# The second network's last layer computed token by token, with its gated units stationary, and added to the residual from PSUM

## The edit

The last layer swaps its operands. Before, the weights of an expert were stationary and the 512 gated tokens moved through, so that the result had features on the partitions. Now, for each of the four graphs, the 128 x 128 gated units are stationary and the weights move, so that the result has tokens on the partitions, as x has. The bias goes the same way, in four products per group, behind one product with zeros that opens the accumulation over the whole bank. ScalarE's copy and TensorE's four transposes of this layer are gone, and VectorE adds out_bank itself to the held x3. f1_add moves in VectorE's list from behind f0_lo7 to behind f0_lo1, and f0's first down piece now waits for it. Other waits follow from that.

```diff
@@ PE_ORDER @@
-    (4, "f1_down4"), (4, "f1_down5"), (2, "g1_project"), (4, "f1_turn"), (1, "f0_down0"),
+    (4, "f1_down4"), (4, "f1_down5"), (2, "g1_project"), (1, "f0_down0"),
@@ ACT_ORDER @@
-    (2, "g1_normed_t"), (3, "p1_exp_next"), (4, "f1_sum"), (3, "p1_exp_gap"), (2, "g1_values"),
+    (2, "g1_normed_t"), (3, "p1_exp_next"), (3, "p1_exp_gap"), (2, "g1_values"),
@@ DVE_ORDER @@
-    (3, "g1_apply"), (2, "f0_lo1"), (4, "p1_route0"), (4, "p1_route1"), (4, "p1_route2"),
+    (3, "g1_apply"), (2, "f0_lo1"), (5, "f1_add"), (4, "p1_route0"), (4, "p1_route1"), (4, "p1_route2"),
...
-    (3, "g1_scores"), (2, "f0_lo5"), (3, "g1_leaky"), (2, "f0_lo6"), (2, "f0_lo7"), (5, "f1_add"),
+    (3, "g1_scores"), (2, "f0_lo5"), (3, "g1_leaky"), (2, "f0_lo6"), (2, "f0_lo7"),
@@ ScalarE @@
-            def f1_tail(g):
-                act.wait_ge(f1["down_done"], nth(g, E1 - 1, E1))
-                earlier(act, f1["sum_flipped"], g)
-                nc.scalar.activation(f1["sum_t"][:, :], out_bank[:, :], ACT.Copy).then_inc(f1["sum_ready"], 1)
@@ VectorE @@
             def f1_tail(g):
-                dve.wait_ge(f1["sum_flipped"], g + 1)
+                dve.wait_ge(f1["down_done"], nth(g, E1 - 1, E1))
                 dve.wait_ge(x3_held_ready, g + 1)
                 if not isinstance(g, int) or g >= 1:
                     dve.wait_ge(x_out, 16 * g)
-                V.tensor_tensor(flat(x4), flat(x3_held), gate_bank[:, :], ALU.add).then_inc(f1["x_ready"], 1)
+                V.tensor_tensor(flat(x4), flat(x3_held), out_bank[:, :], ALU.add).then_inc(f1["x_ready"], 1)
@@ TensorE, f0_down @@
                     if c == 0:
-                        reached(pe, f1["sum_ready"], g, -F1_BEHIND)
+                        reached(pe, f1["x_ready"], g, -F1_BEHIND)
@@ TensorE, f0's turn @@
+            def f0_tail(g):
+                pe.wait_ge(f0["sum_ready"], g + 1)
+                reached(pe, f1["gated_ready"], g, -F1_BEHIND, E1 - 1, E1)
...
@@ TensorE, f1_mid @@
                         reached(pe, f0["x_ready"], g, F1_BEHIND - 1)
-                        if isinstance(g, int):
-                            earlier(pe, f1["x_ready"], g)
@@ TensorE, f1_down @@
                     if e == 0:
                         reached(pe, f0["sum_ready"], g, F1_BEHIND - 1)
-                        M(out_bank[:, :], bias16["b3_f1"][:, :], p1["spread"][:, :], start=True, stop=False)
+                        M(out_bank[:, :], ident16[:, :], zeros16[:, :], start=True, stop=False)
+                        for b in range(GB):
+                            M(per_graph(out_bank, b), per_graph(p1["spread"], b), bias16["b3_f1"][:, :],
+                              start=False, stop=False)
                     pe.wait_ge(f1["gated_ready"], nth(g, e, E1))
-                    M(out_bank[:, :], w3_full[:, columns(e)], f1["gated"][e % 2][:, :], start=False,
-                      stop=e == E1 - 1).then_inc(f1["down_done"], 1)
+                    for b in range(GB):
+                        last = M(per_graph(out_bank, b), per_graph(f1["gated"][e % 2], b),
+                                 w3_full[:, columns(e)], start=False, stop=e == E1 - 1 and b == GB - 1)
+                    last.then_inc(f1["down_done"], 1)
```

More of the change, by code:

```diff
@@ L123, in four_layer_kernel @@
         ones16 = sb("ones16", [KR, P], BF16)
+        zeros16 = sb("zeros16", [P, T], BF16)
         minus_half = sb("minus_half", [P, GB])
@@ L173, in four_layer_kernel @@
                 var_eps=sb(f"{k}_var_eps", [P, GB]), rstd=sb(f"{k}_rstd", [P, GB]),
-                normed=sb(f"{k}_normed", [P, GB, D]), centred=sb(f"{k}_centred", [P, GB, D]),
+                normed=sb(f"{k}_normed", [P, GB, D]),
+                centred=sb(f"{k}_centred", [P, GB, D]) if k in ("g0", "p0") else None,
                 **{s: sem(f"{k}_{s}") for s in ("stats_done", "var_ready", "eps_added", "rstd_ready", "centred_ready",
@@ L248, in four_layer_kernel @@
             gated=[sb(f"f1_gated_{i}", [P, T]) for i in range(2)],
-            sum_t=sb("f1_sum_t", [P, T]),
             **{s: sem(f"f1_{s}") for s in (
                 "up_done", "relu1_ready", "hi1_ready", "lo1_ready", "gate_done", "mid_done",
-                "relu2_ready", "gated_ready", "down_done",
-                "sum_ready", "sum_flipped", "x_ready")})
+                "relu2_ready", "gated_ready", "down_done", "x_ready")})
         first_in = sem("first_in")
@@ L388, in _ @@
             nc.gpsimd.memset(ones16[:, :], 1.0)
+            nc.gpsimd.memset(zeros16[:, :], 0.0)
             nc.gpsimd.memset(minus_half[:, :], -0.5)
@@ L706, in _ @@
                       "p1_hidden": p1_hidden, "p1_exps": p1_exps, "p1_exp_next": p1_exp_next,
-                      "p1_exp_gap": p1_exp_gap, "p1_spread": p1_spread, "t0_sum": f0_tail,
-                      "f1_sum": f1_tail}
+                      "p1_exp_gap": p1_exp_gap, "p1_spread": p1_spread, "t0_sum": f0_tail}
             for k in gnn:
@@ L1307, in f0_down @@
                 return piece
[L1309 to L1319, removed]
+            def f0_tail(g):
+                pe.wait_ge(f0["sum_ready"], g + 1)
+                reached(pe, f1["gated_ready"], g, -F1_BEHIND, E1 - 1, E1)
+                for b in range(GB):
+                    last = nc.tensor.transpose(per_graph(gate_bank, b), per_graph(f0["sum_t"], b),
+                                               ident[:, :])
+                last.then_inc(f0["sum_flipped"], 1)
             def f1_up(e):
@@ L1360, in _ @@
                       "p0_route": p0_route, "p0_turn": p0_spread, "p1_hide": p1_hidden,
-                      "p1_route": p1_route, "p1_turn": p1_spread, "t0_turn": tail(f0),
-                      "f1_turn": tail(f1)}
+                      "p1_route": p1_route, "p1_turn": p1_spread, "t0_turn": f0_tail}
             for k in gnn:
```

## What the kernel has to compute

```python
def _L1_ffn_ref(features, ...):
    rh = relu(features @ router_w1 + router_b1)
    expert_logits = softmax(rh @ router_w2 + router_b2)
    top_w, top_i = top_k(expert_logits, 2)
    routing_weights = softmax(top_w)
    h1 = relu(einsum('bsd,edh->bseh', features, expert_w1) + expert_b1)
    h2 = relu(einsum('bseh,ehf->bsef', h1, expert_w2) + expert_b2)
    expert_out = einsum('bsef,efo->bseo', h2, expert_w3) + expert_b3     # the last layer
    sel = take_along_axis(expert_out, top_i[:, :, :, None], axis=2)
    return sum(sel * routing_weights[..., None], axis=2)

x = x + _L0_gnn_ref(_layernorm(x), adj, ...)
x = x + _L0_ffn_ref(_layernorm(x), ...)
x = x + _L1_gnn_ref(_layernorm(x), adj, ...)
x = x + _L1_ffn_ref(_layernorm(x), ...)
```

## The kernel as it stood

| | before |
|---|---|
| time, median of 3 | 1518.82 us |
| profiled execution | 1516.46 us, span 1514.4 us |
| TensorE busy | 1346.3 us, 89% |
| VectorE busy | 1246.0 us, 82% |
| ScalarE busy | 936.5 us, 62% |
| GpSimd busy | 648.5 us, 43% |
| chain that ended last | PE 63%, DVE 21%, issue 9% |
| granted TensorE clock | 0.991 of full |

### One profiled run, no edit

The page is one execution under the profiler, slowest core; times in us unless marked ns, Lnnn a source line. Parts: engine busy times, 40 slices in busy tenths (PEclk is TensorE's granted clock), DMA queues, the critical chain, the costliest instruction groups (busy, mean ns, idle before and its releaser), DMA issues.

```text
span 1514.4 us, 27655 instructions
## 1 busy us (share of the span) xinstructions
PE 1346.3 (89%) x6820; PEld 954.6 (63%) x6820; DVE 1246.0 (82%) x3782; ACT 936.5 (62%) x2113; POOL 648.5 (43%) x977
## 2 busy tenths in 40 slices
PE   2588999999999999999999999999999999999876
PEld 1456666667666666666666666666666766666543
DVE  5568888888888888888888889888888988887653
ACT  1245666666666766666666666667666666666544
POOL 3445444445444444544444454444444443443120
PEclk9989999999999999999999999999999999999999
DMA  3100000000000000000000000000000000000000
GB/s 114 35 22 22 28 22 22 18 23 28 28 28 21 28 14 21 28 28 28 21 28 14 21 28 28 28 21 28 14 21 28 28 28 21 28 14 8 15 8 14
DMA packets 72399, 37.71 MB, mean 25 GB/s; under 512 B 3889, under 2 KB 71601, under 8 KB 72369
## 3 DMA queue, kind: packets, MB, share of 16 engines
q1 hardware_dynamic: 71360, 37.04, 8.2%
q10 hardware_dynamic: 1008, 0.33, 0.1%
HBM read 28.97 MB, written 8.39 MB: 25 GB/s over the span
## 4 chain that ended last, share of the span: by engine, by line
PE 63%; DVE 21%; issue 9%; ACT 3%; POOL 1%; DVEq 1%; SPq 1%; DMA 0%; ACTq 0%; POOLq 0%
PE out_bank L1354 8%; PE hid_bank L1091 7%; PE hid_bank L1093 7%; PE hid_bank L1092 7%; DVE f_lo L1022 6%; PE out_bank L1091 4%; PE out_bank L1093 4%; PE out_bank L1092 4%; DVE f_gated L1035 4%; PE hid_bank L1292 3%; PE value_bank L1187 3%; PE gate_bank L1341 2%; DVE g_scores L846 2%; PE value_bank L1233 2%; DVE x L885 2%
## 5 line engine op out<-in xcount | busy, mean ns | idle before, releaser
L693 ACT ACTIVATE f_relu<-hid_bank,b_f 128x512 f32<-128x512 f32 x192 | 132.3, 689 | 219.0 <-PE hid_bank L1093 218.9
L1091 PE MATMUL hid_bank<-p_hi,w_f_hi 128*128 128x512 f32 x448 | 230.6, 515 | 1.4 <-ACT p_spread L646 1.4
L655 ACT ACTIVATE f_hi<-hid_bank 128x512 fp32r<-128x512 f32 x256 | 153.3, 599 | 121.5 <-PE hid_bank L1093 93.8
L1035 DVE TENSOR_TENSOR f_gated<-f_relu,gate_bank 128x512 f32<-128x512 f32 x192 | 130.8, 681 | 118.5 <-PE out_bank L1354 107.7
L1022 DVE TENSOR_TENSOR f_lo<-f_relu,f_hi 128x512 fp32r<-128x512 f32 x192 | 211.5, 1102 | 10.1 <-ACT f_hi L682 9.6
L1354 PE MATMUL out_bank<-f_gated,w_full 128*128 128x512 f32 x384 | 193.7, 600 | 0.6 <-DVE f_gated L1035 0.6
L519 POOL TENSOR_TENSOR p_lo<-p_full,p_hi 128x512 fp32r<-128x512 f32 x64 | 81.9, 1280 | 243.6 <-ACT p_full L613 243.6
L1006 DVE SCALAR_TENSOR_TENSOR f_lo<-hid_bank,f_hi 128x512 fp32r<-128x512 f32 x256 | 171.9, 681 | 8.9 <-ACT f_hi L655 5.6
L1093 PE MATMUL hid_bank<-p_hi,w_f_lo 128*128 128x512 f32 x448 | 178.9, 399 | 0.0
L1092 PE MATMUL hid_bank<-p_lo,w_f_hi 128*128 128x512 f32 x448 | 177.8, 397 | 0.0
L671 ACT ACTIVATE f_relu<-hid_bank,b_f 128x512 f32<-128x512 f32 x192 | 132.3, 689 | 2.3 <-PE hid_bank L1093 1.7
(11 more groups left out here) (155 smaller groups left out, 3334.6 us busy)
## 6 DMA issues: line engine op xcount, KB each, us to landing
g_adj<-in_adj SPq DMA_DIRECT2D x64, 256.0 KB, 3.1
x<-in_x SPq DMA_DIRECT2D x32, 256.0 KB, 2.9
out_x<-x SPq DMA_DIRECT2D x32, 256.0 KB, 2.3
w_f_raw<-in_f_w SPq DMA_DIRECT2D x2, 512.0 KB, 6.0
w_f_raw<-in_f_w SPq DMA_DIRECT2D x2, 384.0 KB, 6.9
b_f_raw<-in_f_b SPq DMA_DIRECT2D x1, 512.0 KB, 3.4
pick_f<-in_gate_pick SPq DMA_DIRECT2D x1, 384.0 KB, 4.2
w_full<-in_f_w SPq DMA_DIRECT2D x1, 384.0 KB, 4.8
```

The costliest lines, as they stand in the source:

```text
L655: nc.scalar.activation(f0["hi"][c % 3][:, :], f0_bank[c][:, :], ACT.Relu)\
L693: nc.scalar.activation(f1["relu2"][e % 2][:, :], f1_mid_bank[e][:, :], ACT.Relu, bias=b2_f1[:, e:e + 1])\
L1035: V.tensor_tensor(f1["gated"][e % 2][:, :], f1["relu2"][e % 2][:, :], gate_bank[:, :], ALU.mult).then_inc(f1["gated_ready"], 1)
L1091: M(bank[:, :], hi[w][:, cols], x_hi[:, :], start=start, stop=False)
```

## Forecast, written ahead of the run

TensorE, almost never idle, and VectorE, handing it operands just in time, bound the steady part in turns. About 29 groups at 3.5 to 4.2 us give 102 to 122 us, middle 116, so 1635 us, 8 in 10 between 1595 and 1665.

## Measured

The edit cost 7.6% of the run time.

The changed kernel took 1633.14 us, the median of four runs (1632.29 to 1635.16), against 1518.62 us before on the same chip: a ratio of 1.0759, 95% interval 1.074 to 1.0778. It is 114.5 us slower.

What follows compares the result with a forecast made beforehand.

Steps and rivals of the forecast that it cites:

- the place of the add decides, and not the layer's form on TensorE: TensorE's change is nearly even: swap 0.03 us six times and zeros and bias 0.25 us, against 0.45 us back; f1_add's place decides.
- A standstill of some 3.5 us, 0.6 us for the add, and all behind it about 4.1 us later: VectorE, between f0_lo1 and the router's first step: waits 3.5 us for the last down, adds 0.6 us, delays the rest 4.1 us.
- The same 4.1 us for the copy of g_src_dst: In VectorE's list behind f1_add: the copy of g_src_dst, at 837.31 us before, also comes about 4.1 us later.
- That GpSimd's parts reach TensorE's transposes with no slack, so that TensorE is late by nearly the whole 4 us: GpSimd makes parts from the g_src_dst copy; TensorE transposes them at 839.95 us without slack, so is late by nearly 4 us.
- The way to TensorE: The delay passes from VectorE's copy of g_src_dst through GpSimd's parts to TensorE's transposes, nearly 4 us late.
- That TensorE would pay by waiting alone: TensorE, late by nearly 4 us a group, has next to no idle time to make it up.
- 29 groups at about 4 us: About 29 of 32 groups have f0 work beside the add; 3.5 to 4.2 us each gives 102 to 122 us.

## Looking back

### Why the prediction was right in its result, and where its steps missed

The main cause is the new place of f1_add in VectorE's list. It stands behind f0_lo1 and waits for the last down, while TensorE needs f0_lo1 for a product that it does before the last two downs; so VectorE must stand still, 3.7 us in every steady group (the 26 between the first add and the shorter groups at the end). With the add moved ten pieces later in the list and all else as changed, the kernel took 1527.87 us instead of 1633.14. With the wait alone put into the old kernel, it took 1585.05 us instead of 1517.12.

- **That the place of the add decides, and not the layer's form on TensorE,** was right. The downs take 1.80 us a pair in the chain, where they took 1.72; zeros and bias take 0.45 us instead of 0.23. That is 6 x 0.04 + 0.22 = 0.46 us more a group, and the transposes given back had taken 0.45 us. The prediction had 0.43 against 0.45. With the add moved, 10.8 us were left over 32 groups; how they divide between the layer and the 0.34 us of wait that remained is open.
- **A standstill of some 3.5 us, 0.6 us for the add, and all behind it about 4.1 us later** was right up to the router's first step: the standstill is 3.7 us, and the router's first step follows f0_lo1 4.39 us later than before.
- **The same 4.1 us for the copy of g_src_dst** missed: from f0_lo1 to this copy it was 5.05 us and is 8.59, which is 3.54 us more. The term left out is a routing step that had been held up. Before, this step of 24 elements per partition took 1.04 us, because GpSimd's sum of x ran beside it; now GpSimd's sum falls into the standstill, and the step takes 0.18 us.
- **That GpSimd's parts reach TensorE's transposes with no slack, so that TensorE is late by nearly the whole 4 us,** was wrong. Before, GpSimd's last part ended at 838.78 us (838.57 and 0.21), and TensorE took it up at 839.95 us, when it got to it; in the changed kernel it takes it up 0.06 us after its end. So about 1.1 us of the delay were swallowed there, and the transposes come 2.43 us later behind f0_lo1. A group at full clock became 46.85 - 44.02 = 2.83 us longer, not 4. Where the other 0.4 us lie is open.
- **The way to TensorE** was only one of two. The prediction had the copy of g_src_dst and GpSimd's parts. TensorE's wait came first at g1_project, 2.42 us, by a way that it did not see: the router's third step on VectorE, p1_exps on ScalarE, g1_normed_t behind it in ScalarE's list, then g1_project. The two are nearly equally long, so that closing one leaves the loss to the other. With the add three routing steps later g1_project waited no more, TensorE waited 1.60 us for GpSimd's parts instead, and the kernel still took 1584.15 us. With the wait alone in the old kernel it was the other way round: 1.63 us in front of g1_project, none for the parts.
- **That TensorE would pay by waiting alone** left out its clock, and this filled the gap by chance. In 16 of the 26 steady groups (those with adds 48.2 to 48.5 us apart, the other ten 46.8 to 46.9) the clock fell behind it to 1.2 GHz for a while, and those groups took 1.6 us more. With g1_normed_t ahead of p1_exps the kernel took 1604.55 us, 28.6 us less than 1633.14, with none of the long groups.

The sum: 26 steady groups at 2.8 us are 73 us, the clock in 16 of them is 16 x 1.6 = 26 us, and the other 16 us or so lie for the most part in the groups at the end, with their own standstills and a lower clock in the last two of the page's 40 slices, 7 and 8 tenths where it had been 9 in both. The prediction had 29 groups at about 4 us. That the forecast of 1635 us came out so near is luck: one term too large, 1.2 us in each of 26 groups or about 30 us, and one left out, 26 us of clock, were of like size.

### What to carry to other kernels

When a piece moves in the list of an engine that works in order, look for what the other engine has to do between the piece ahead of it and the one that it now waits for; if a product of the piece ahead is needed first, a standstill is built in, and its length can be read from the old timeline. The price is that length less the slack of whoever comes next, so read the slack too: the start of the consumer against the end of its input. And follow every way from the standstill to the engine that is never idle, as here two were of nearly the same length, and with TensorE freed from one of them 67 us of the loss stayed. Ten pieces later in the list were worth 105 us here (1633.14 to 1527.87), without a change to the work.

### What the runs showed of the hardware that was not expected

**In these runs the clock went with how idle time was divided.** The timeline of TensorE shows the same idle time of 2.42 us in front of g1_project at 848.65 and at 895.50 us; behind the second the granted clock was 0.55 in the mean for 3.8 us, and behind the first it was 1.00. What decides between the two is open: the 26 us ahead of them look alike, TensorE busy for 23.9 us at a granted clock of 1.00. With g1_normed_t ahead of p1_exps in ScalarE's list, the idle time was cut into 1.05 and 1.42 us, about as much in all, and no steady group was a long one (46.7 to 46.9 us each). The Trainium skill (Perfetto Trace Analysis, Matmul Optimizations) says that "The matmul engine dynamically scales power based on utilization, so it's important that matmuls execute back-to-back in batches." The traces agree in that the granted clock fell right behind an idle time, and the price is here: 1.6 us for each group in which it fell.

**A small VectorE step waits for the rest of a GpSimd operation.** GpSimd's and VectorE's timelines of the kernel before:

```profile
833.63 1.28 POOL L499 TENSOR_TENSOR x<-x,mixed_relu 128x512 f32<-128x512 f32 x1 [2.15 <-ACT mixed_relu L595]
```

```profile
833.71 0.18 DVE L951 TENSOR_REDUCE p_rank_top<-p_ranked 128x4 f32<-128x24 f32 x1
833.92 1.04 DVE L953 TENSOR_TENSOR p_first<-p_ranked,p_rank_top 128x24 f32<-128x24 f32 x1
834.99 0.18 DVE L956 SCALAR_TENSOR_TENSOR p_others<-p_first,p_shifted 128x24 f32<-128x24 f32 x1
```

GpSimd's sum ends at 834.91 us and the step of 24 elements per partition at 834.96; its like in the changed kernel, with GpSimd idle, took 0.18 us. The reduction ahead of it, with one input, also ran beside GpSimd's sum and took 0.18 us. The Trainium skill (SBUF — State Buffer, Who interferes with whom) states that a VectorE instruction with two inputs in SBUF contends with a GpSimd instruction that reads SBUF; it calls the shared port pair an exclusive lock, and says that the order of issue decides who blocks. The trace agrees: both instructions read two SBUF tiles, VectorE's started second, and the ends lie 0.05 us apart. So the standstill of VectorE gave back 0.86 us a group by itself, because GpSimd's sum then ran while VectorE stood still.
